# A graph network with feed-forward layers: rows behind the last feed-forward kept on chip, output loads and stores on two queues

### What is the reference?

```python
# L1 gnn, its end
agg = jax.ops.segment_sum(he, dst, num_segments=n)
x = triplet_h + agg
y = layernorm(x, ln_res_g, ln_res_b)
y = jax.nn.gelu(y @ W_in + b_in, approximate=False) @ W_out + b_out
return x + y                      # x3
...
# L1 ffn, as the kernel orders it: slice weights w = softmax over slices of x3, per head;
# slice tokens from w and x3; attention among the tokens gives mo; then
out = w @ mo + b_out + x3
```

### What does the change do?

In `values_stage` the store of a tile's `x3` rows goes to the tile's place in `AGG3` in SBUF instead of HBM. In `slice_output` the load of `x3` is gone and VectorE adds `AGG3` directly; SyncE issues only the loads of `wsl`, each as soon as its buffer has been transposed; GpSimd issues the stores of the result. The HBM tensor `x3` and the buffers `xl` are removed.

```diff
@@ values_stage
-                    s.dma_start(m.x3[bass.ds(home[i - 1] * P, P), :], e.x3[:, 1 - k, :]).then_inc(x3_out[1 - k], 16)
+                    s.dma_start(at(m.AGG3, home[i - 1])[:, 0:D], e.x3[:, 1 - k, :]).then_inc(x3_out[1 - k], 16)
@@ slice_output
         @block.sync
         def _(s):
-            def load(t):
+            for t in range(NT):
+                if t >= 3:
+                    s.wait_ge(turned, t - 2)
                 s.dma_start(e.wst[:, t % 3, :], m.wsl[t * P:(t + 1) * P, :]).then_inc(w_in[t % 3], 16)
-                s.dma_start(e.xl[:, t % 3, :], m.x3[t * P:(t + 1) * P, :]).then_inc(x_in[t % 3], 16)
-            for t in range(3):
-                load(t)
+
+        @block.gpsimd
+        def _(g):
             for t in range(NT):
-                s.wait_ge(summed, t + 1)
+                g.wait_ge(summed, t + 1)
                 n = LAST if t == NT - 1 else P
-                s.dma_start(out[t * P:t * P + n, :], e.ot[0:n, t % 2, :]).then_inc(stored[t % 2], 16)
-                if t + 3 < NT:
-                    s.wait_ge(turned, t + 1)
-                    load(t + 3)
-            s.wait_ge(stored[0], 16 * (NT // 2 + 1))
-            s.wait_ge(stored[1], 16 * (NT // 2))
+                g.dma_start(out[t * P:t * P + n, :], e.ot[0:n, t % 2, :]).then_inc(stored[t % 2], 16)
+            g.wait_ge(stored[0], 16 * (NT // 2 + 1))
+            g.wait_ge(stored[1], 16 * (NT // 2))
...
-                v.wait_ge(x_in[t % 3], 16 * (t // 3 + 1))
-                v.tensor_tensor(e.ot[:, k, :], e.ot[:, k, :], e.xl[:, t % 3, :], ALU.add).then_inc(summed, 1)
+                v.tensor_tensor(e.ot[:, k, :], e.ot[:, k, :], m.AGG3[:, t, 0:D], ALU.add).then_inc(summed, 1)
```

More of the change, by code:

```diff
@@ L2115, in slice_output @@
     turned, turn_read, prod, summed, biased = (sem(n) for n in ("turned", "turn_read", "product", "summed", "biased"))
-    w_in, x_in = ([sem(f"{n}{k}") for k in range(3)] for n in ("w_in", "x_in"))
+    w_in = [sem(f"w_in{k}") for k in range(3)]
     stored = [sem(f"stored{k}") for k in range(2)]
@@ L2229, in gnn_program @@
         m.wsl = dr("wsl", (NP, INNER))
-        m.x3 = dr("x3", (NP, D))
         m.qt, m.vt = dr("qt", (NP, D)), dr("vt", (NP, D))
@@ L2264, in gnn_program @@
         e.xb, e.xrow, e.zrow, e.x3, e.ot = (part(hb, (2, D)) for _ in range(5))
-        e.xl = hb[:, 0:3 * D].rearrange("p (a b) -> p a b", a=3)
         e.hs, e.hs2 = part(hb, (D,)), part(hb, (2, D))
```

### What did one profiled run look like?

How to read it: one execution, slowest core, us unless ns; L and a number is a source line. 1 busy time by engine, 2 the same in 40 slices (tenths; PEclk the granted TensorE clock), 3 DMA queues, 4 the chain that set the end, 5 groups by cost and what they waited for, 6 DMA issues and landing times. The chain is left out here.

```text
span 6262.2 us, 73097 instructions
## 1 busy us (share of the span) xinstructions
PE 4961.5 (79%) x18396; PEld 3298.8 (53%) x18396; DVE 3522.3 (56%) x8623; ACT 2481.6 (40%) x6090; POOL 3395.9 (54%) x3503
## 2 busy tenths in 40 slices
PE   6999989999998888888628666666218888888866
PEld 3444445555554666777515444444216566556645
DVE  4222235544553667667476666666476666666642
ACT  2333345555553333333213111111016777777741
POOL 0000047777775777777404777777316667666620
PEclk9999999999999888898869888888658888888879
DMA  5433356566565333333414333333513333333314
GB/s 182 160 148 146 153 175 193 188 191 190 188 189 167 110 109 111 109 110 110 80 60 159 105 105 105 105 105 105 80 49 105 107 107 106 107 107 104 108 54 148
DMA packets 355449, 789.17 MB, mean 126 GB/s; under 512 B 86732, under 2 KB 180071, under 8 KB 354662
## 3 DMA queue, kind: packets, MB, share of 16 engines
q0 software_dynamic: 160960, 438.39, 24.8%
q1 hardware_dynamic: 164262, 241.34, 12.2%
q10 hardware_dynamic: 29824, 104.78, 4.3%
HBM read 513.84 MB, written 270.39 MB: 125 GB/s over the span
## 5 line engine op out<-in xcount | busy, mean ns | idle before, releaser
L682 POOL DMA_INDIRECT G<-hrel,TCI x1666 | 1621.6, 973 | 1232.9 <-POOLq L165 630.9
L733 DVE TENSOR_TENSOR R<-bank,R 128x257 f32 (+2 forms) x2498 | 1065.1, 426 | 978.1 <-PE bank L725 480.0
L673 PE MATMUL bank<-R,SC 128*128 128x512 f32 x3136 | 1432.4, 594 | 3.7 <-ACT SC L810 1.8
L1665 POOL DMA_INDIRECT G<-vt,TSI x832 | 837.8, 1007 | 378.5 <-issue 212.4
L1381 POOL DMA_INDIRECT G<-qt,TSI x832 | 789.7, 949 | 261.5 <-issue 143.0
L673 PEld LDWEIGHTS bank<-R,SC 128*128 128x128 f32 x3136 | 587.9, 190 | 561.4 <-issue 519.5
L1884 PE MATMUL bank<-GS,OH 128*128 128x264 f32 x1664 | 581.2, 445 | 163.7 <-DVE R L733 146.4
L1101 PE MATMUL bank<-G,OH 128*128 128x256 f32 x1666 | 549.8, 442 | 164.9 <-DVE R L733 140.8
L1406 PE MATMUL bank<-R,GS 128*128 x1664 | 534.0, 477 | 81.7 <-issue 44.6
L1425 DVE TENSOR_TENSOR R<-bank,G 128x512 f32<-128x512 f32 x416 | 287.5, 691 | 362.0 <-DMA G<-qt,TSI 320.4
L1374 ACT ACTIVATE GS<-bank 128x512 f32<-128x512 f32 x208 | 124.2, 597 | 913.0 <-PE bank L1391 913.0
(11 more groups left out here) (400 smaller groups left out, 7089.3 us busy)
## 6 DMA issues: line engine op xcount, KB each, us to landing
hrel<-SC ACTq DMA_DIRECT2D x196, 512.0 KB, 2.6
hrel<-SC SPq DMA_DIRECT2D x196, 512.0 KB, 3.0
G<-hrel,TCI POOLq DMA_INDIRECT x1666, 2.8
G<-qt,TSI POOLq DMA_INDIRECT x832, 2.7
G<-vt,TSI POOLq DMA_INDIRECT x832, 2.8
R<-x SPq DMA_DIRECT2D x98, 128.0 KB, 2.9
wsl<-R SPq DMA_DIRECT2D x49, 256.0 KB, 2.1
R<-wsl SPq DMA_DIRECT2D x49, 256.0 KB, 2.8
```

Of the source, the lines that this page charges most:

```text
L673: last = pe.matmul(bank[:, :], ht[:, k, c, :], wt[:, c, 2 * p:2 * p + 2, :].rearrange("p r o -> p (r o)"), start=(c == 0), stop=(c == 1))
L682: g.indirect_dma_start(m.G[:, (s % BATCH) * D:(s % BATCH + 1) * D], None, rows, bass.IndirectOffsetOnAxis(ap=m.TCI[:, s:s + 1], axis=0)).t ...
L733: v.tensor_tensor(acc, banks[s % len(banks)][:, 0:width], acc, ALU.add).then_inc(added, 1)
L1665: g.indirect_dma_start(g8[:, st % BATCH, :], None, m.vt, bass.IndirectOffsetOnAxis(ap=m.TSI[:, st:st + 1], axis=0)).then_inc(landed[st % B ...
```

### How long did it take before?

| | |
|---|---|
| median of 3 runs | 6263.31 us (6263.27 to 6263.63) |
| profiled execution | 6263.91 us, its span 6262.2 us |
| busy: TensorE, VectorE, ScalarE, GpSimd | 79%, 56%, 40%, 54% |
| mean granted TensorE clock | 0.885 |
| last stage, first load issued to the span's end | 6087.0 to 6262.2 us |
| DMA traffic, 6110 to 6130 us | 157 GB/s, engines 51% busy |

### What was predicted before the run?

The prediction took TensorE's waits for slice-weight loads behind SyncE's stores as the last stage's limit. With TensorE setting the pace, 49 us less, minus 8 us for clock and 2 us for the last store: 6224 us, range 6213 to 6245.

### What happened to the run time?

The edit saved 0.89% of the run time.

| | before | after |
|---|---|---|
| median | 6263.47 us (6263.27 to 6271.19, 4 runs) | 6208.51 us (6206.16 to 6213.93, 4 runs) |
| ratio | | 0.9911, 95% interval 0.9893 to 0.9928 |
| span of the profiled execution | 6262.2 us | 6206.8 us |

The kernel became 55 us faster.

The account below looks back on a forecast made before the run.

Parts of the forecast that it names:

- this mechanism: Last stage: the weights' load, behind tile t's store in SyncE's order, makes TensorE wait 1.94 us per pair; removing it saves 49 us.
- the transfers were not the limit: Last stage: dropping the x3 load, 128 KB of 512 KB a tile, was not counted as a gain.
- TensorE's pace: Last stage: TensorE alone needs 2.34 us a tile and should set the pace, 108 us for 46 tiles.
- The 8 us taken off for a lower clock: Last stage: 3.41 us average against pairs at 3.2 looked like a lower granted clock that stays or grows; 8 us off.
- 3.2 us for a reload: Last stage: with loads alone on SyncE, reloading a slice-weight buffer costs some 3.2 us.
- 4.7 us of cover: Last stage: a buffer's reload has two tiles of TensorE's work, 4.7 us, to hide in.
- the load would be hidden: Last stage: a reload of some 3.2 us fits within 4.7 us of TensorE's work, so TensorE sets the pace.
- GpSimd's stores: Last stage: 1.0 us issue, 2.8 us landing, 0.9 us VectorE make 4.7 us, just fitting two output buffers; at most a small wait.
- The way to a slower kernel that was named: Last stage: a GpSimd store takes some 6.5 us, VectorE waits, pace 3.7 us a tile, 6277 us; chance of slower 0.03.
- The later last store: End of the last stage: 2 us taken off the gain for a last store that comes later.

### Why the direction was right and the size was not

**The main cause.** The gain is SyncE's order. In the kernel before, the load of slice weights for tile t+3 stood behind the store of tile t, and the store waits until VectorE is done with tile t, though the load's buffer had been free since TensorE transposed tile t. So a ring of two sums, a store's issue, a load of 2.8 us, transposes and a product set the pace, 156.9 us for 46 tiles. With the loads alone on SyncE and the stores on GpSimd, TensorE sets it: 99.6 us. When only the order was changed and `x3` still went through HBM, the kernel took 6208.38 us, beside the full change's 6208.51, and in both the 46 tiles take 99.6 us. (The two were measured at different times, between which the kernel before moved by 4.5 us; that the stage's rows agree is the stronger evidence.) When the full change had one wait added, so that a load again waits for VectorE's sum, it took 6253.19 us, and the 46 tiles 146.9 us. The prediction named this mechanism, and it held.

**The rows on chip bring nothing that can be measured.** With them alone, and the old order of SyncE, the kernel took 6257.16 us against 6258.97 for the one before, a ratio of 0.9995 (0.9985 to 1.0004). The prediction said that the transfers were not the limit, and this held: the last stage moved 245 GB/s with `x3` in HBM and TensorE busy for 20.00 of 20 us, against 157 GB/s when it was slow. The values stage, where the rows are now stored on chip, shows no change either: the last stage's first load was issued at 6086.35 us, before at 6087.00, within the 4.5 us by which that time differs between profiles.

**TensorE's pace was mis-sized: 2.34 us a tile was forecast, it is 2.17.** The prediction took the tile behind the long wait as one without a wait. It looked only at the matmul row, which shows no idle time. The row of TensorE's weight loads beside it (`PEld`), in the timeline of the kernel before, tells otherwise:

```profile
6146.35 0.42 PEld L2144 LDWEIGHTS bank<-ident,R 128*128 128x128 f32 x4 [0.35 <-DMA R<-wsl]
6146.36 0.66 PE L2144 MATMUL bank<-ident,R 128*128 128x128 f32 x4
```

The second load of each pair was late as well, and weight loads that would have overlapped the product did not. 46 x (2.34 - 2.17) = 8 us of the gain were missed by this step.

**The 8 us taken off for a lower clock were not there to lose.** The prediction saw an average of 3.41 us a tile beside pairs at 3.2 and put the difference down to a lower granted clock that would stay or grow when TensorE is busier. No run shows such a term. In the trace before, the granted clock is below 1.00 at one place of the 46 tiles only:

```profile
6198.00:6202.00 4.00, 4.00 (x15) 3.28 (x14) 0.10 (x1) 0.60 (x1) 0.00 (x0) 0.57 0.32 108
```

It lengthened one tile to 3.9 us and its pair to 8.1, some 1.5 us in all. The rest of the difference is in the ring itself: of the 23 pairs that these tiles make, 19 took 6.4 to 7.1 us, 6.59 on average (the pair that the prediction went by is the shortest of all, 6.38), and three took 7.7 to 8.0 with a load that came later than usual. Such delays vanished with the ring: in the kernel after a load is issued as soon as its buffer is transposed (6139.28), arrives some 2.8 us later by the rows of the kernel before (6141.26 to 6144.02), and is needed 5.7 us after its issue, three tiles on (6144.94). The prediction's 3.2 us for a reload counted the issue twice and its 4.7 us of cover counted two tiles; both lean to the safe side, and that the load would be hidden held. In the kernel after, the stretch from 6097 to 6197 us has TensorE busy for 100.00 of 100 us at a clock of 1.00. Of TensorE's clock gate the Trainium skill ("TensorE: Matmul & The Clock Gate", section "HAM oscillation — how this bites in real kernels") says that waits for DMA between short bursts let the clock fall. By that, a TensorE that waits less does not lose clock, the opposite of the deduction; the trace agrees that no clock was lost, at 1.00 throughout the busy stretch, though most of the waits before had lost none either.

The two errors add up to 16 us, and the forecast, 39 us, was 16 us short of the measured 55. That is more than the 4.5 us by which times differ between measurements.

**GpSimd's stores: about right.** The prediction expected them to land just in time for two output buffers, with a small wait at most; it took 1.0 us for the issue from the gathers, and a store's took 0.54. From the first load of the last stage on (6086 to 6200 us), VectorE waited for a store 5 times, 9.0 us in all. With `x3` in HBM it was 20 times and 30.5 us in the same window. Neither cost TensorE anything: VectorE is idle for 1.3 us of each tile otherwise, and TensorE writes its products into two banks, so there was room for these waits. The way to a slower kernel that was named, a store so slow that the pace becomes 3.7 us, did not come. The later last store was forecast at 2 us, without a working, and measured 2.5.

**GpSimd was not needed for most of it.** With the kernel before changed in one place, the weights' load issued ahead of the store on SyncE itself, it took 6213.32 us, 46 of the 51 us that the order alone with stores on GpSimd brings against the same runs of before (6258.97). On "DMA: Bandwidth & Descriptors", section "Issuing engines are not separate DMA queues", the Trainium skill says that spreading transfers over several issuing engines saves only the time in which a sequencer issues them. No run here tests a second engine for bandwidth alone: the swap on SyncE and the loads and stores on two engines, with `x3` in HBM, move the same bytes. But the runs show a saving that this does not count: a second engine, or a swap in the first, takes a transfer out from behind another one's wait. The store's issue costs 0.34 us; the wait for VectorE ahead of the load cost 47.3 us over the stage's 46 tiles when it was put back in the kernel after (146.9 us against 99.6).

### What carries over to other kernels?

In an engine's instruction order a wait holds up every transfer behind it: for each load in a loop, compare what its own buffer waits for with what stands in front of it, and put the loads ahead of stores that wait for the end of the tile, or on another engine. To see what such a loop would run at without the wait, count the loop's instructions where neither the matmul row nor the weight-load row shows idle time; a row just behind a stall is not such a place. Keeping data on chip was no gain here, where the load could be hidden.

### What did the runs show of the hardware that was not expected?

A result store issued by GpSimd ends the kernel later than one by SyncE. In the kernel after, VectorE's last sum ends at 6199.94 us and the span at 6206.8, 6.9 us later; in the kernel before these are 6257.91 and 6262.2, 4.3 us. The three kernels with stores on GpSimd all need 11.8 to 11.9 us behind the last transposes, the three with stores on SyncE 9.3. The issue itself explains little of it: 0.28 us until GpSimd takes it up and 0.60 us for it, against 0.34 us on SyncE. For the first byte alone the Trainium skill ("DMA: Bandwidth & Descriptors", section "Latency and other measured facts") gives some 1 us by GpSimd's path and some 0.6 us by SyncE's; no run here shows the first byte by itself; the whole difference is 2.5 us, and which part of the path takes the rest stays open.

In the kernel before, the granted clock was 0.57 on average from 6198 to 6202 us, so for most of that at the lower of its two levels (1.2 GHz), behind a wait of 2.06 us, while behind a longer one of 2.96 us in the same loop it stayed at 1.00. The timeline of the kernel before:

```profile
6164.91 0.66 PE L2144 MATMUL bank<-ident,R 128*128 128x128 f32 x4 [2.96 <-DMA R<-wsl]
...
6197.79 0.92 PE L2144 MATMUL bank<-ident,R 128*128 128x128 f32 x4 [2.06 <-DMA R<-wsl]
```

The same four transposes take 0.66 us in the first row and 0.92 in the second, in which the clock falls. So the length of the last wait alone does not decide it; what does is left open by these runs. The kernel with the rows on chip and SyncE's old order shows such a place too (0.59 from 6198 to 6202 us); in the 46 tiles of the four other kernels the clock stays at 1.00, also where loads that wait for VectorE made TensorE wait at every other tile.
